# Sharing PSUM banks, sums and tanhs between the gates of an LSTM step

**Trace summary.** One profiled execution on the slowest core, in us unless ns is written; L12 is line 12 of the kernel. 1 busy time (PEld: TensorE's weight loads), 2 busy tenths in 40 slices (PEclk: granted clock), 3 DMA queues, 4 the chain that ended last, 5 costly groups with the idle time before them and its releaser, 6 DMA issues. The chain is left out here.

```text
span 17652.1 us, 934188 instructions
## 1 busy us (share of the span) xinstructions
PE 12653.0 (72%) x375188; PEld 11646.6 (66%) x375188; DVE 10826.1 (61%) x90503; ACT 5772.6 (33%) x38649; POOL 2587.5 (15%) x1609
## 2 busy tenths in 40 slices
PE   1333344367888888888888888888888888888886
PEld 1222233246777777777777777777777777777775
DVE  2333211137777777777777777777777777777776
ACT  0000000033333333333333333333333333333333
POOL 0888888700000000000000000000000000000000
PEclk5666666675555555555555555555555555555555
DMA  3444444410000000000000000000000000000000
GB/s 102 72 72 72 68 68 68 70 65 12 1 1 1 1 1 1 1 1 1 1 1 1 1 1 1 1 1 1 1 1 1 1 1 1 1 1 1 1 1 15
DMA packets 938625, 317.06 MB, mean 18 GB/s; under 512 B 750941, under 2 KB 908138, under 8 KB 938596
## 3 DMA queue, kind: packets, MB, share of 16 engines
q0 software_dynamic: 435200, 207.54, 7.8%
q1 hardware_dynamic: 503396, 109.17, 3.1%
HBM read 150.06 MB, written 150.93 MB: 17 GB/s over the span
## 5 line engine op out<-in xcount | busy, mean ns | idle before, releaser
L1230 PE MATMUL bank<-hrest,whh 128*128 128x3 bf16 (+1 forms) x300000 | 9059.5, 166 | 2418.0 <-DVE hrest L1363 2418.0
L1230 PEld LDWEIGHTS bank<-hrest,whh 128*128 128x128 bf16 x300000 | 8531.6, 104 | 2976.0 <-DVE hrest L1363 2975.5
L1304 ACT ACTIVATE gates<-zi 128x3 f32<-128x3 f32 x12500 | 2286.5, 207 | 8175.9 <-DVE zi L1342 8175.9
L1342 DVE TENSOR_REDUCE zi<-bank 128x3 f32<-128x9 f32 x12500 | 2042.6, 167 | 2735.6 <-PE bank L1230 2735.6
L1230 PE MATMUL bank<-xsteps,wih 128*128 128x15 bf16 (+1 forms) x60048 | 2713.6, 174 | 0.0
L1308 ACT ACTIVATE og<-zo 128x1 f32<-128x1 f32 x12500 | 2431.8, 195 | 0.0
L1312 ACT ACTIVATE tc<-gates 128x1 f32<-128x1 f32 x12500 | 2427.1, 195 | 0.0
L1363 DVE SCALAR_TENSOR_TENSOR hrest<-og,tc 128x1 f32<-128x1 f32 x12500 | 1953.7, 156 | 749.0 <-ACT tc L1312 127.5
L1230 PEld LDWEIGHTS bank<-xsteps,wih 128*128 128x128 bf16 x60048 | 2278.9, 104 | 0.0
L1373 DVE TENSOR_TENSOR hrest<-hrest 128x1 f32<-128x1 f32 x12500 | 1993.0, 159 | 216.0
L1368 DVE TENSOR_TENSOR hrest<-hrest 128x1 f32<-128x1 f32 x12500 | 1958.1, 157 | 217.4 <-issue 0.2
(11 more groups left out here) (169 smaller groups left out, 3569.1 us busy)
## 6 DMA issues: line engine op xcount, KB each, us to landing
ht<-acc_d SPq DMA_DIRECT2D x100, 250.0 KB
xsteps<-x_d SPq DMA_DIRECT2D x1252, 7.5 KB, 1.7
U<-hrest SPq DMA_DIRECT2D x1250, 5.0 KB, 1.7
acc_d<-zero SPq DMA_DIRECT2D x24, 796.9 KB
rows<-xn_d,staged_i POOLq DMA_INDIRECT x800, 4.0
acc_d<-sums,target POOLq DMA_INDIRECT x800, 6.1
x_d<-x SPq DMA_DIRECT2D x25, 375.0 KB, 2.3
xall<-in_x SPq DMA_DIRECT2D x5, 1250.0 KB
```

The costliest lines, as they stand in the source:

```text
L1230: return nc.tensor.matmul(to, w, v, start=start, stop=True, skip_group_check=True)
L1304: nc.scalar.activation(gates[:, k, 0:6:2], zi[:, k, :], ACT.Tanh).then_inc(ifg_act[k], 1)
L1342: nc.vector.tensor_reduce(zi[:, k, :], gi[k][b][:, s], axis=AX.X, op=ALU.add)\
```

**Starting point.**

- time, median of 3 runs: 17648.16 us (17641.51 to 17658.78)
- profiled execution, its own time: 17654.13 us
- its span: 17652.1 us
- PE busy in the span: 12653.0 us (72%)
- DVE busy: 10826.1 us (61%)
- ACT busy: 5772.6 us (33%)
- mean granted TensorE clock: 0.537 of full speed
- LSTM products `bank<-hrest,whh`: x300000, mean 166 ns each, overlapping

**Task.**

```python
B, T, D, H, L = (16, 512, 256, 256, 2)   # not used as sizes here: x is (6250, 256), hidden size 256

x_proj = jnp.einsum('btd,gd->btg', x, W_ih) + b_ih + b_hh
def step(carry, xp):
    h, c = carry
    gates = xp + h @ W_hh.T
    i, f, g, o = jnp.split(gates, 4, axis=-1)
    c = jax.nn.sigmoid(f) * c + jax.nn.sigmoid(i) * jnp.tanh(g)
    h = jax.nn.sigmoid(o) * jnp.tanh(c)
    return ((h, c), h)
_, hs = jax.lax.scan(step, (h0, c0), jnp.swapaxes(x_proj, 0, 1))
```

**Patch.** The output gate of half 0 moves into the bank of half 0's gates i, f and g. One reduction now gives four sums of half 0, and one tanh all four gates. Half 1 keeps a separate output gate, in banks 4 and 5. The order of the products changes: all 24 of half 0 and 6 of half 1 come ahead of the signal that half 0's gates are made; then come 12 of half 1's cell gates, then its 6 of the output gate. Banks 6 and 7 are free of products; the gate sums `zi` and the tanhs of the cell `tc` of half 0 and 1 go there instead of SBUF. The number of products stays 48 a step; VectorE loses one reduction and ScalarE one tanh a step.

```diff
-            zi = sb("zi", [128, KD, 3], F32, st)
-            zo = sb("zo", [128, KD], F32, st)
-            gates = sb("gates", [128, KD, 6], F32, st)
-            og = sb("og", [128, KD], F32, st)
+            zi = [bank[6][:, 0:4], bank[7][:, 0:3]]
+            tc = [bank[6][:, 4:5], bank[7][:, 4:5]]
+            zo = sb("zo", [128, 1], F32, st)
+            gates = sb("gates", [128, KD, 8], F32, st)
+            og1 = sb("og1", [128, 1], F32, st)
+            og = [gates[:, 0, 6:7], og1[:]]
             uv = sb("uv", [128, KD, 4], F32, st)
-            tc = sb("tc", [128, KD], F32, st)
...
+            NG_ = (4, 3)
...
                     pe.wait_ge(h1_ready[0], t + 1)
-                    ogate(0, 0, 2)
-                    ifg(0, 0, 2)
-                    ifg(1, 0, 2)
+                    gates_of(0, 0, 2)
+                    gates_of(1, 0, 2)
                     pe.wait_ge(h2_ready[0], t + 1)
-                    ifg(0, 0, 1)
-                    ifg(1, 0, 1)
+                    gates_of(0, 0, 1)
+                    gates_of(1, 0, 1)
                     pe.wait_ge(h1_ready[1], t + 1)
-                    ifg(1, 1, 2)
+                    gates_of(0, 1, 2)
                     pe.wait_ge(h3_ready[0], t + 1)
-                    ifg(0, 0, 0)
-                    ifg(0, 1, 2)
+                    gates_of(0, 0, 0)
                     pe.wait_ge(h2_ready[1], t + 1)
-                    ifg(0, 1, 1)
-                    ifg(1, 1, 1)
+                    gates_of(0, 1, 1)
                     pe.wait_ge(h3_ready[1], t + 1)
-                    ifg(0, 1, 0).then_inc(ifg_made[0], 1)
-                    ifg(1, 0, 0)
-                    ifg(1, 1, 0).then_inc(ifg_made[1], 1)
+                    gates_of(0, 1, 0).then_inc(ifg_made[0], 1)
+                    gates_of(1, 0, 0)
+                    gates_of(1, 1, 2)
+                    gates_of(1, 1, 1)
+                    gates_of(1, 1, 0).then_inc(ifg_made[1], 1)
                     for p in (2, 1, 0):
                         for k in range(KD):
-                            if (k, p) != (0, 2):
-                                last = ogate(0, k, p)
-                    last.then_inc(o_made_[0], 1)
-                    for p in (2, 1, 0):
-                        for k in range(KD):
-                            last = ogate(1, k, p)
-                    last.then_inc(o_made_[1], 1)
+                            last = ogate(k, p)
+                    last.then_inc(o_made_, 1)
...
-                    tanh_ifg(0)
-                    tanh_ifg(1)
-                    tanh_o(0)
+                    tanh_gates(0)
+                    tanh_gates(1)
                     tanh_cell(0)
-                    tanh_o(1)
+                    tanh_o()
                     tanh_cell(1)
...
-                    sum_ifg(0)
-                    sum_ifg(1)
-                    sum_o(0)
+                    sum_gates(0)
+                    sum_gates(1)
                     new_cell(0)
-                    sum_o(1)
+                    sum_o()
                     new_cell(1)
                     state1(0)
                     state2(0)
```

More of the change, by code:

```diff
@@ L1162, in gps_layer_kernel @@
             hpart = hrest[:].bitcast(BF16).rearrange("p c t (k e) -> p c t k e", e=2)[:, :, :, :, 1]
-            zi = sb("zi", [128, KD, 3], F32, st)
-            zo = sb("zo", [128, KD], F32, st)
-            gates = sb("gates", [128, KD, 6], F32, st)
-            og = sb("og", [128, KD], F32, st)
+            zi = [bank[6][:, 0:4], bank[7][:, 0:3]]
[4 more added lines that the diff above has]
+            og = [gates[:, 0, 6:7], og1[:]]
             uv = sb("uv", [128, KD, 4], F32, st)
-            tc = sb("tc", [128, KD], F32, st)
             first_tanh = sb("first_tanh", [128, 2], F32, st)
[L1170 to L1173, removed]
+            NG_ = (4, 3)
+            gi = [[bank[2 * k + b][:, 0:B * NG_[k] * PARTS].rearrange("p (t g c) -> p t g c", t=B, c=PARTS)
+                   for b in range(2)] for k in range(KD)]
+            go = [bank[4 + b][:, 0:B * PARTS].rearrange("p (t c) -> p t c", t=B) for b in range(2)]
             def pair(name):
@@ L1181, in gps_layer_kernel @@
             h1_ready, h2_ready, h3_ready = pair("h1_ready"), pair("h2_ready"), pair("h3_ready")
-            ifg_made, o_made_, ifg_summed, o_summed = (pair("ifg_made"), pair("ogate_made"), pair("ifg_summed"),
-                                                       pair("ogate_summed"))
-            ifg_act, o_act, c_ready, tc_ready = pair("ifg_act"), pair("ogate_act"), pair("c_ready"), pair("tc_ready")
+            ifg_made, o_made_, ifg_summed, o_summed = (pair("ifg_made"), sem("ogate_made"), pair("ifg_summed"),
+                                                       sem("ogate_summed"))
+            ifg_act, o_act, c_ready, tc_ready = pair("ifg_act"), sem("ogate_act"), pair("c_ready"), pair("tc_ready")
             h_out = [sem(f"h_out{b}") for b in range(2)]
@@ L1221, in projection @@
                     for m in range(KD):
-                        to = gi[m][b][:, :, g, :] if g < 3 else go[m][b]
+                        to = gi[m][b][:, :, g, :] if g < NG_[m] else go[b]
                         cols = slice((KD * g + m) * 128, (KD * g + m + 1) * 128)
-                        yield to[:, :, 0:1], gbias[:, cols], ones[:].rearrange("p (t c) -> p t c", c=1), g in (0, 3)
+                        yield to[:, :, 0:1], gbias[:, cols], ones[:].rearrange("p (t c) -> p t c", c=1), g == 0 or g == NG_[m]
                         for p in range(PARTS):
@@ L1246, in body, with gates_of @@
                     before = (b * B + s - 1) % (2 * B)
-                    def ifg(m, k, p):
-                        for g in range(3):
+                    def gates_of(m, k, p):
+                        for g in range(NG_[m]):
                             cols = slice((KD * g + m) * 128, (KD * g + m + 1) * 128)
@@ L1253, in ifg, with ogate @@
                         return last
-                    def ogate(m, k, p):
-                        cols = slice((KD * 3 + m) * 128, (KD * 3 + m + 1) * 128)
-                        return matmul(go[m][b][:, s, 0:PARTS - p], whh[:, p, k, cols],
+                    def ogate(k, p):
+                        cols = slice((KD * 3 + 1) * 128, (KD * 3 + 2) * 128)
+                        return matmul(go[b][:, s, 0:PARTS - p], whh[:, p, k, cols],
                                       hpart[:, 0:PARTS - p, before, k], False)
@@ L1300, in body, with tanh_gates, tanh_o @@
                 def body(t, i, b, s):
-                    def tanh_ifg(k):
+                    def tanh_gates(k):
                         act.wait_ge(ifg_summed[k], t + 1)
[L1304 to L1308, removed]
+                        nc.scalar.activation(gates[:, k, 0:2 * NG_[k]:2], zi[k], ACT.Tanh).then_inc(ifg_act[k], 1)
+                    def tanh_o():
+                        act.wait_ge(o_summed, t + 1)
+                        nc.scalar.activation(og[1], zo[:], ACT.Tanh).then_inc(o_act, 1)
                     def tanh_cell(k):
                         act.wait_ge(c_ready[k], t + 1)
-                        nc.scalar.activation(tc[:, k:k + 1], gates[:, k, 5:6], ACT.Tanh).then_inc(tc_ready[k], 1)
-                    tanh_ifg(0)
-                    tanh_ifg(1)
-                    tanh_o(0)
+                        nc.scalar.activation(tc[k], gates[:, k, 5:6], ACT.Tanh).then_inc(tc_ready[k], 1)
+                    tanh_gates(0)
+                    tanh_gates(1)
                     tanh_cell(0)
-                    tanh_o(1)
+                    tanh_o()
                     tanh_cell(1)
@@ L1338, in body, with sum_gates, sum_o @@
                     at = b * B + s
-                    def sum_ifg(k):
+                    def sum_gates(k):
                         dve.wait_ge(ifg_made[k], t + 1)
[L1342 to L1348, removed]
+                        nc.vector.tensor_reduce(zi[k], gi[k][b][:, s], axis=AX.X, op=ALU.add).then_inc(ifg_summed[k], 1)
+                    def sum_o():
+                        dve.wait_ge(o_made_, t + 1)
+                        nc.vector.tensor_reduce(zo[:], go[b][:, s], axis=AX.X, op=ALU.add).then_inc(o_summed, 1)
                     def new_cell(k):
@@ L1362, in state1 @@
                             dve.wait_ge(h_out[b], 16 * i)
-                        stt(out=hrest[:, 0, at, k:k + 1], in0=og[:, k:k + 1], scalar=1.0, in1=tc[:, k:k + 1],
+                        stt(out=hrest[:, 0, at, k:k + 1], in0=og[k], scalar=1.0, in1=tc[k],
                             op0=ALU.add, op1=ALU.mult).then_inc(h1_ready[k], 1)
```

**Outcome.** New time over old: 0.9731, so faster.

The changed kernel took 17178.51 us (median of 4 runs, 17166.22 to 17180.76), the kernel before 17651.21 us beside it. The ratio is 0.9731, with a 95% interval of 0.9719 to 0.9743: faster by 2.7%. Over 6,250 steps the 473 us are 76 ns a step. The prediction had 10 ns.

What follows compares the result with a forecast made beforehand. The prediction took half 0's loop in the LSTM step as the bound: +0.01 us, less half of 24 ns to 24 ns for the cell tanh, about -0.01 us a step, -63 us over 6,250 steps: 17590 us, between 17380 and 17780.

Steps and rivals of the forecast that it cites:

- the ring: LSTM step as a loop: products to half 0's sum 1.03 us, to cell update 0.44, to state 0.44, to products 0.22.
- One product fewer ahead of half 0's signal: TensorE's products in the LSTM step: 30 instead of 31 stand ahead of half 0's signal, making it 0.027 us earlier.
- The gain is used up by half 1's later sum: VectorE: half 1's sum at 0.30 us, half 0's cell update one 0.15 us slot later, using up TensorE's 0.027 us.
- The forecast of +10 ns: LSTM step before any tanh gain: half 0's cell update at 0.45 instead of 0.44 us, leaving +0.01 us.
- beside the path: Half 0's gate tanh on ScalarE: reading a bank gains the 24 ns, but off the path that sets the step.
- Half of the 24 ns to 24 ns for the cell tanh: ScalarE's cell tanh, on the path, writes a bank: gain of half of 24 ns to 24 ns a step.
- That the dropped sum and tanh gain nothing by themselves: VectorE's removed sum and ScalarE's removed tanh stood in waits that the new wait replaces; no gain counted.
- The strongest way to the other side: VectorE waits longer or writes banks slower, 0.02 us a step, no tanh gain: 17775 us; slower by over 0.2%: chance 0.29.

**Why the prediction was wrong: the sizes in the ring, one by one.**

The time fell by 2.7%, to 17178.51 us, against a forecast of 17590 us and a lower bound of 17380 us. The direction was right and the price was too small by a factor of almost eight: 76 ns a step were measured, 10 ns forecast. The forecast gain came from the cell tanh alone, which did give one, so the direction was not luck, but the larger part of the gain came where none was expected. The main cause is placement: with the merged gates and the new order kept, but sums and cell tanhs back in SBUF, the kernel took 17530.8 us; moving them into the free banks took off 352.3 us (56 ns a step) of the 473. The merge's own part, 20 ns a step, is one product fewer ahead of half 0's signal. All runs with sums or tanhs in banks have the merged gates; what placement gives without the merge was not tried.

**The ring is right.** That the end is set by the loop of half 0's sum, gate tanh, cell update, cell tanh, state and products was argued from the timeline, and the runs bear it out: what shortened a leg of it shortened the step by as much. The four legs, 440 + 440 + 217 + 1034 ns, make up the step before (2131 of 2133 ns), and 419 + 411 + 213 + 1010 ns the step after (2053 ns).

**One product fewer ahead of half 0's signal: right.** It was priced at 27 ns. The leg from the first product to the sum fell by 24 ns. With one product of half 1 put back ahead of the signal, the leg went back to 1034 ns and the time up to 17311.32 us, 21 ns a step. The few ns missing from 27 are a short wait of TensorE for the last part of the state, which the products now reach early: in the trace of the changed kernel the 27th product's weights are loaded 30 ns behind the ones before and the 28th product starts 32 ns behind the 27th, where 27 ns is the rule; with the product of half 1 put back ahead of that wait, both are 27 ns.

**"The gain is used up by half 1's later sum": this step failed, and it cost most.** The prediction took VectorE to be held 0.15 us by each sum, from the spacing of the three sums in the profile (0.29 us for two), and so put half 0's cell update 0.15 us behind half 1's sum, 0.45 us behind the place of the first sum before the change. That spacing was a wait for the products and not the engine's own pace: six and then five products of 27 ns stand between the signals, and with one product moved behind half 0's signal the third sum started 26 ns later while the cell update stayed where it was. With one more sum put on VectorE between half 1's sum and half 0's cell update the hold itself was measured: 84 ns for a gate sum, 68 ns for a small one. In the changed kernel half 1's sum starts at 320 ns, VectorE is free for the update at about 320 + 84 = 404 ns, and the update starts at 419 ns, 32 ns after its tanh ended (the tanh starts at 212 and takes 175). It waits for the tanh, as before the change: in all seven kernels without the extra sum the update starts 32 or 33 ns behind the end of its tanh, whether half 1's sum started at 160, 293 or 320 ns. Two terms were wrong through this one. The forecast of +10 ns was 37 ns by which the update would stand further behind its own half's sum, less the 27 ns of the product; that leg did not grow by 37 ns but shrank by 21, which makes 58 ns a step. The 21 are the gain of the gate tanh, which had been put beside the path and was on it. With only the gate sums moved into the banks the time fell from 17530.8 to 17385.29 us, 23 ns a step. The trace of the kernel before had the answer: although VectorE's operations last 150 to 170 ns each, the sum of half 1's output gate starts 89 ns (median) behind half 0's cell update there, and half 1's cell update 73 ns behind that sum. In the step whose half 0 cell update starts at 10002.13 us these are the rows:

```profile
10002.22 0.15 DVE L1347 TENSOR_REDUCE zo<-bank 128x1 f32<-128x3 f32 x1
10002.29 0.16 DVE L1352 CUSTOM_DVE_ANT_1 uv<-gates 128x4 f32<-128x4 f32 x1
```

The Trainium skill, "VectorE: DVE Perf Modes", section "The DRAIN you can't avoid", says that the next operation does not start until the pipe is empty, and then that one which is not held starts earlier. The trace shows the second of the two here: the next operation starts 84 ns into one that lasts 175 ns, so the time shown for such a small operation is not the time for which it holds the engine.

**"Half of the 24 ns to 24 ns for the cell tanh": right in kind, too small.** Some 20 ns a step were reckoned; the legs from cell update to state and on to the first product gave 29 and 4 ns. The 24 ns came from two ScalarE operations of 250 elements, 469 ns out of a bank and 493 ns out of SBUF. Half 0's cell tanh, one element long, fell from 203 to 174 ns once it wrote a bank. VectorE's state operation, which reads it there, fell from 160 to 155 ns. With only the cell tanhs moved into the banks the time fell from 17530.8 to 17324.84 us, 33 ns a step.

The Trainium skill, "ScalarE: Activation LUTs", section "Step-by-step: what each stage is for", calls PSUM the lower-latency destination for ScalarE. The trace agrees, with 29 ns of 203 for the write. For the source, "VectorE: DVE Perf Modes" of the Trainium skill, section "The TRN2 errata", gives ScalarE a fixed part of 224 cycles out of SBUF and 172 out of PSUM at 1.2 GHz, by which the gate tanh would be an estimated 43 ns shorter. The trace agrees in direction and shows 31 ns (206 to 175).

**That the dropped sum and tanh gain nothing by themselves: right.** The prediction had them standing in waits only. With the merge kept and the data in SBUF, the legs from sum to cell update (442 ns) and on to the state (440 ns) were those of the kernel before (440 and 440), though VectorE and ScalarE had one operation fewer each.

**The strongest way to the other side did not come about.** VectorE does write a bank more slowly, 179 against 171 ns for the gate sum, but the tanh behind it gives back 31 ns. The sum of the measured terms is -24 - 21 - 29 - 4 = -78 ns a step. The two profiled executions differ by 78 ns a step (488 us), the median times by 76.

**What to carry to other kernels.**

Before a spacing of instructions in a timeline is used as the engine's pace, ask what each of them waited for: count the products between the signals, and look for the smallest spacing in the same rows where nothing was awaited. In this ring of tiny operations, a ScalarE operation that read or wrote a free PSUM bank instead of SBUF was some 30 ns shorter; that was worth 23 ns a turn for the gate tanh, whose sum had to be written to the bank, and 33 ns for the cell tanh, and the two gains added up, since both stand on the ring. And a product taken out ahead of a signal pays only if no earlier wait takes its place: the one whose removal opened a gap of TensorE before the second part of the state gave nothing.

**What the runs showed of the hardware that was not expected.**

- VectorE, where the next operation waited for nothing, started it 68 to 84 ns behind the start of a sum that the trace shows for 150 to 175 ns.
- ScalarE's tanh of one to four elements took 203 to 207 ns with both sides in SBUF, and 174 to 175 ns with either its source or its destination in a bank. Some one-element tanhs with both sides in SBUF took less: half 1's output gate 186 to 187 ns in every kernel, half 1's cell tanh in the kernel before 187 ns against 203 ns for half 0's. Both started 92 to 110 ns behind another one-element tanh; a cell tanh that started 96 ns behind a gate tanh took 203 ns, so it is not the nearness alone, and what separates the two was not tried.
- TensorE, started after a wait, has 46 to 48 ns between its first two products and 27 ns from then on; a wait in the middle of its products seems to cost a part of this too (42 and 48 ns instead of 27 and 27 in the run where a product was moved behind half 0's signal), but a wait short enough, of 5 to 7 ns, showed as one longer interval of 32 or 34 ns and no more.
